# A mixture-of-experts and attention block on one core: a semaphore of its own for the down weights, a bank of its own for the last tile, and later assumed operands in the planner

## What was changed

- Loads of `Wd` count on semaphores `stage_d_in`, loads of `Wg` and `Wu` on `stage_in`. The copy of the first expert's gate and up weights (`sg 0`) waits for two loads and is one instruction of 128x1024 on ScalarE, where it was two of 128x512 (`sg 0`, `sgx`). VectorE's low parts stay two instructions.
- In the last block the down products of the last tile of rows go to a ring bank, and the last residual addition of 128x512 is two of 128x256, stored by two DMAs.
- The planner takes operands of `rec` as ready 1.5 us later and of `nm` 1.0 us later than its model gives, when it orders VectorE. `PERIOD`, the distance of attention groups in chunks, goes from 4.5 to 4.45, and the target of `sd 1` from 0.9 to 0.3.
- The matmuls ahead of the first transposes go from 16 to 13.

```diff
-WARM = 16
+WARM = 13
-M0, PERIOD = 27.6, 4.5
+M0, PERIOD = 27.6, 4.45
-        sd = (-8.85, 0.9)[e] if e < NWD else ...
+        sd = (-8.85, 0.3)[e] if e < NWD else ...
+LATE = {"rec": 1.5, "nm": 1.0}
...
-            t = max(free[e], ready[key] + (0.0 if e != "pe" or ...
+            t = max(free[e], ready[key] + (LATE.get(o["item"][0], 0.0) if e == "dve" else 0.0) + (0.0 if e != "pe" or ...
...
-            add("act", ("sg", 0), 0.55, ("sp", "ld", 0))
-            add("act", ("sgx",), 0.55, ("sp", "ld", 0), then=[("act", "xt", 0, 1)])
+            add("act", ("sg", 0), 1.0, ("sp", "ld", 0))
...
+                takes=("last",) if n == NCH - CB and i == QT - 1 else None)
...
-                        b_ = dn[i // 2][:, i % 2 * D:(i % 2 + 1) * D]
+                        apart = q == NBLOCK - 1 and i == QT - 1
+                        if apart and k == 0 and TURN["last",] > 0:
+                            pe.wait_ge(ra_free[BANK["last",]], TURN["last",])
+                        b_ = rbank(("last",))[:, 0:D] if apart else dn[i // 2][:, i % 2 * D:(i % 2 + 1) * D]
...
-                        act.wait_ge(stage_in[e % NSTAGE], 48 * (e // NSTAGE + 1))
+                        act.wait_ge(stage_in[e % NSTAGE], 32 * (e // NSTAGE + 1))
...
-                        act.wait_ge(stage_in[e % NSTAGE], 48 * (e // NSTAGE + 1))
+                        act.wait_ge(stage_d_in[e % NSTAGE], 16 * (e // NSTAGE + 1))
                         nc.scalar.activation(wd[e % NWD][:, :, 0:D], ...
...
-                        for m in range(2):
+                        for m in range(2 if q < NBLOCK - 1 else 1):
...
+                        if q == NBLOCK - 1:
+                            for i, sums_of in ((2, dn[1]), (3, rbank(("last",)))):
+                                dve.wait_ge(*((half_done, q + 2) if i == 2 else (down_done, CB * (q + 1))))
+                                xt = x_res[:, b * QT + i, :]
+                                nc.vector.tensor_tensor(xt, sums_of[:, 0:D], xt, ALU.add).then_inc(x_done, 1)
...
+                        for k, (i, size) in enumerate(((0, 2), (2, 2)) if q < NBLOCK - 1 else ((0, 2), (2, 1), (3, 1))):
```

More of the change, by code:

```diff
@@ L110, in schedule @@
         sg = (-9.46, -8.8, 0.4, 3.3, 5.2, 7.6, 9.3, 11.0)[e]
-        sd = (-8.85, 0.9)[e] if e < NWD else down[FT * (e - NWD) + FT - 1] + 0.42
+        sd = (-8.85, 0.3)[e] if e < NWD else down[FT * (e - NWD) + FT - 1] + 0.42
         put(sg, ("sg", e))
@@ L274, in earliest @@
             e = o["eng"]
-            t = max(free[e], ready[key] + (0.0 if e != "pe" or o["item"][1:2] == (0,) else MARGIN.get(o["item"][0], 0.0)))
+            t = max(free[e], ready[key] + (LATE.get(o["item"][0], 0.0) if e == "dve" else 0.0) + (0.0 if e != "pe" or o["item"][1:2] == (0,) else MARGIN.get(o["item"][0], 0.0)))
             if o["port"]:
@@ L370, in plan @@
         if e == 0:
-            add("act", ("sg", 0), 0.55, ("sp", "ld", 0))
-            add("act", ("sgx",), 0.55, ("sp", "ld", 0), then=[("act", "xt", 0, 1)])
+            add("act", ("sg", 0), 1.0, ("sp", "ld", 0))
             add("dve", ("sg", 0), 0.62, ("act", "sg", 0), port=True, then=[("dve", "ln", 0, 0)])
-            add("dve", ("sgx",), 0.62, ("act", "sgx"), port=True, then=[("dve", "xt", 0, 1)])
+            add("dve", ("sgx",), 0.62, ("act", "sg", 0), port=True, then=[("dve", "xt", 0, 1)])
         else:
@@ L422, in plan @@
         for i in range(QT):
-            add("pe", ("d", n, i), 0.355, *([("pool", "lo", n)] + ready if i == 0 else []))
+            add("pe", ("d", n, i), 0.355, *([("pool", "lo", n)] + ready if i == 0 else []),
+                takes=("last",) if n == NCH - CB and i == QT - 1 else None)
     for q in range(NBLOCK):
@@ L672, in build @@
         stage_in = [sem(f"stage_in{i}") for i in range(NSTAGE)]
+        stage_d_in = [sem(f"stage_d_in{i}") for i in range(NSTAGE)]
         consts = sem("consts")
@@ L833, in _ @@
                         w_hi, w_lo = wd[m % NWD][:, f, 0:D], wd[m % NWD][:, f, D:2 * D]
-                        b_ = dn[i // 2][:, i % 2 * D:(i % 2 + 1) * D]
+                        apart = q == NBLOCK - 1 and i == QT - 1
+                        if apart and k == 0 and TURN["last",] > 0:
+                            pe.wait_ge(ra_free[BANK["last",]], TURN["last",])
+                        b_ = rbank(("last",))[:, 0:D] if apart else dn[i // 2][:, i % 2 * D:(i % 2 + 1) * D]
                         h_hi, h_lo = (h[n % NHT][:, i * P:(i + 1) * P] for h in (ht_hi, ht_lo))
-                        mm(b_, h_hi, w_hi, start=k == 0 and i % 2 == 0, stop=False, skip_group_check=True)
+                        mm(b_, h_hi, w_hi, start=k == 0 and (i % 2 == 0 or apart), stop=False, skip_group_check=True)
                         mm(b_, h_hi, w_lo, start=False, stop=False, skip_group_check=True)
@@ L840, in _ @@
                             last.then_inc(down_done, 1)
-                        if k == CB - 1 and i == 1:
+                        if k == CB - 1 and (i == 1 or i == 2 and q == NBLOCK - 1):
                             last.then_inc(half_done, 1)
@@ L979, in _ @@
                         e = it[1]
-                        act.wait_ge(stage_in[e % NSTAGE], 48 * (e // NSTAGE + 1))
[L981 to L988, removed]
+                        act.wait_ge(stage_in[e % NSTAGE], 32 * (e // NSTAGE + 1))
+                        nc.scalar.activation(wgu_hi[:, e, :, :], stage[e % NSTAGE][:, :, 0:2 * F],
                                              ACT.Copy).then_inc(g_hi, 1)
@@ L1000, in _ @@
                         i = (E + k) % NSTAGE
-                        act.wait_ge(stage_in[i], 48 * ((E + k) // NSTAGE) + 32)
+                        act.wait_ge(stage_in[i], 32 * ((E + k) // NSTAGE + 1))
                         for w in range(2):
@@ L1220, in _ @@
                         else:
-                            dve.wait_ge(g_hi, e + 2)
+                            dve.wait_ge(g_hi, e + 1)
                             nc.vector.tensor_tensor(wgu_lo[:, e, :, :], stage[e % NSTAGE][:, :, 0:2 * F],
@@ L1224, in _ @@
                     if kind == "sgx":
-                        dve.wait_ge(g_hi, 2)
+                        dve.wait_ge(g_hi, 1)
                         nc.vector.tensor_tensor(halves_of(wgu_lo[:, 0, :, :], 1), halves_of(stage[0][:, :, 0:2 * F], 1),
@@ L1419, in _ @@
                         e = it[1]
-                        pool.wait_ge(g_hi, e + 2)
+                        pool.wait_ge(g_hi, e + 1)
                         nc.gpsimd.tensor_tensor(wgu_lo[:, e, :, :], stage[e % NSTAGE][:, :, 0:2 * F],
@@ L1468, in _ @@
                             sp.dma_start(stage[i][:, :, w * D:(w + 1) * D],
-                                         A[name][e].rearrange("(k p) f -> p k f", p=P)).then_inc(stage_in[i], 16)
+                                         A[name][e].rearrange("(k p) f -> p k f", p=P)
+                                         ).then_inc(stage_d_in[i] if name == "Wd" else stage_in[i], 16)
                     if kind == "la":
@@ L1552, in _ @@
                         b = q % BATCH
[L1553 to L1557, removed]
+                        for k, (i, size) in enumerate(((0, 2), (2, 2)) if q < NBLOCK - 1 else ((0, 2), (2, 1), (3, 1))):
+                            sp.wait_ge(x_done, 2 * q + k + 1)
+                            rows = out[b * T + i * P:b * T + (i + size) * P, :].rearrange("(i p) d -> p i d", p=P)
+                            sp.dma_start(rows, x_res[:, b * QT + i:b * QT + i + size, :]).then_inc(out_sem, 16)
+                sp.wait_ge(out_sem, 32 * BATCH + 16)
 def kernel(**inputs):
```

## What the kernel has to compute

```python
def ffn(x):                                   # E = 8 experts, F = 256
    weights = golden_weights(x, Wr, temperature)
    gate = einsum('btd,edf->betf', x, Wg)
    up = einsum('btd,edf->betf', x, Wu)
    h = silu(gate) * up
    e_out = einsum('betf,efd->betd', h, Wd)
    return einsum('bte,betd->btd', weights, e_out)

def attn(x):                                  # 16 heads of 16, causal softmax
    q, k, v = (split_heads(x @ W.T + b) for W, b in ((Wq, bq), (Wk, bk), (Wv, bv)))
    p = softmax(where(causal, -inf, q @ k.T / 4))
    return merge_heads(p @ v) @ Wo.T + bo

x = x + 0.5 * ffn(layernorm(x))
x = x + attn(layernorm(x))
x = x + 0.5 * ffn(layernorm(x))
```

## Where the time went without the edit

| what | before |
|---|---|
| device time, median of 3 | 744.22 us |
| the profiled execution: its time, its span | 745.51 us, 743.6 us |
| TensorE (PE) busy | 731.7 us, 98% |
| VectorE (DVE) / GpSimd (POOL) / ScalarE (ACT) busy | 471.7 / 416.6 / 348.7 us |
| mean granted clock of TensorE | 0.998 |
| TensorE waiting for the DMA `q_st<-mp`, one time | 2.0 us |
| VectorE waiting for the DMA `den<-ctx_rows`, 7 times | 13.3 us, longest 4.4 us |
| the first projection matmul of TensorE starts at | 11.38 us |

### One profiled run, no edit

How to read it: one execution, slowest core, us unless ns; L and a number is a source line. 1 busy time by engine, 2 the same in 40 slices (tenths; PEclk the granted TensorE clock), 3 DMA queues, 4 the chain that set the end, 5 groups by cost and what they waited for, 6 DMA issues and landing times.

```text
span 743.6 us, 13761 instructions
## 1 busy us (share of the span) xinstructions
PE 731.7 (98%) x4712; PEld 587.6 (79%) x4712; DVE 471.7 (63%) x1307; ACT 348.7 (47%) x663; POOL 416.6 (56%) x497
## 2 busy tenths in 40 slices
PE   7999999999999989999999999999999999999998
PEld 6888889877778767777777778777777778888887
DVE  5978855866566747778557757964658533563333
ACT  5456346254465534656445456454364552422322
POOL 2687484554663525844555853463554665646663
PEclk9999999999999999999999999999999999999999
DMA  8455224734233633324652423654322233223331
GB/s 284 161 181 176 84 92 123 191 113 139 76 106 115 170 104 96 112 92 130 173 151 57 136 83 108 161 138 146 118 70 97 87 111 110 85 73 130 112 101 56
DMA packets 69717, 90.20 MB, mean 121 GB/s; under 512 B 13200, under 2 KB 49424, under 8 KB 69648
## 3 DMA queue, kind: packets, MB, share of 16 engines
q1 hardware_dynamic: 67184, 88.75, 38.9%
q10 hardware_dynamic: 2464, 0.58, 0.4%
HBM read 72.10 MB, written 17.04 MB: 120 GB/s over the span
## 4 chain that ended last, share of the span: by engine, by line
PE 83%; DMA 4%; SPq 3%; DVE 2%; POOL 1%; issue 1%; ACT 1%; ACTq 0%; POOLq 0%; DVEq 0%
PE ra L814 14%; PE ra L816 13%; PE ra L815 13%; PE dn L836 7%; PE dn L837 7%; PE dn L838 7%; PE ra L935 4%; PE ra L919 4%; PE ra L947 4%; SPq L1519 2%; PE ra L775 2%; PE ra L895 1%; PE ra L908 1%; PE ra L897 1%; PE ra L896 1%; PE ra L910 1%
## 5 line engine op out<-in xcount | busy, mean ns | idle before, releaser
L1437 POOL TENSOR_TENSOR hid<-hid,wb 128x512 f32<-128x512 f32 x124 | 162.4, 1312 | 171.2 <-DVE hid L1291 160.4
L814 PE MATMUL ra<-xt_hi,wgu_hi 128*128 128x512 f32 x508 | 219.3, 432 | 0.1
L1441 POOL TENSOR_TENSOR ht_lo<-hid,ht_hi 128x512 fp32r<-128x512 f32 x124 | 162.3, 1311 | 98.8 <-ACT ht_hi L1057 98.6
L816 PE MATMUL ra<-xt_lo,wgu_hi 128*128 128x512 f32 x508 | 200.6, 395 | 0.0
L815 PE MATMUL ra<-xt_hi,wgu_lo 128*128 128x512 f32 x508 | 200.4, 394 | 0.0
L836 PE MATMUL dn<-wd,ht_hi 128*128 128x256 f32 x512 | 163.0, 318 | 0.7 <-POOL ht_lo L1441 0.7
L1283 DVE SCALAR_TENSOR_TENSOR hid<-hid,ra 128x512 f32<-128x512 f32 x125 | 85.6, 684 | 115.3 <-ACT hid L1049 114.5
L1343 DVE CUSTOM_DVE_ANT_0 junk<-ra,mask 128x128 bf16<-128x128 f32 (+3 forms) x256 | 115.1, 485 | 64.9 <-PE ra L919 62.8
L837 PE MATMUL dn<-wd,ht_hi 128*128 128x256 f32 x512 | 143.6, 281 | 0.0
L838 PE MATMUL dn<-wd,ht_lo 128*128 128x256 f32 x512 | 143.5, 280 | 0.0
L1057 ACT ACTIVATE ht_hi<-hid 128x512 fp32r<-128x512 f32 x124 | 78.0, 629 | 138.4 <-POOL hid L1437 111.0
(11 more groups left out here) (170 smaller groups left out, 807.6 us busy)
## 6 DMA issues: line engine op xcount, KB each, us to landing
wd<-wd_parts SPq DMA_DIRECT2D x56, 512.0 KB, 3.9
wb<-wts_rows SPq DMA_DIRECT2D x62, 256.0 KB, 3.9
qk_parts<-parts SPq DMA_DIRECT2D x32, 192.0 KB, 2.2
q_st<-qk_parts SPq DMA_DIRECT2D x96, 64.0 KB, 2.6
k_st<-qk_parts SPq DMA_DIRECT2D x96, 64.0 KB, 2.4
wd_parts<-wd SPq DMA_DIRECT2D x8, 512.0 KB, 3.8
ctx_rows<-cx SPq DMA_DIRECT2D x16, 256.0 KB, 2.7
stage<-in_Wg SPq DMA_DIRECT2D x8, 256.0 KB, 4.4
```

Source lines behind the costliest of these rows:

```text
L814: mm(b_, w_hi, xt_hi[q % 2][:, c, :], start=c == 0, stop=False)
L816: last = mm(b_, w_hi, xt_lo[q % 2][:, c, :], start=False, stop=c == KT - 1)
L1437: nc.gpsimd.tensor_tensor(tb, tb, wb[m % NWB][:, :], ALU.mult).then_inc(hw_done, 1)
L1441: nc.gpsimd.tensor_tensor(ht_lo[n % NHT][:, :], hidden(n)[:, :], f32(ht_hi[n % NHT][:, :]), ALU.subtract).then_inc(lo_done, 1)
```

## Expected

TensorE is busy 98% of the span, so only its idle time, lower clock or the two ends could be won. 744.2 - 3.7 - 0.2 + 0.2 = 740.5 us, plus a 0.5 us wait: 741.0 us, range 739.8 to 744.6.

## Timing with the edit

About level: a run takes 0.25% less time than it did.

The changed kernel takes 743.09 us (median of 16 runs, 742.48 to 743.95) against 744.86 us for the kernel before on the same chips (16 runs, 743.82 to 746.47). The ratio is 0.9975, with a 95% interval of 0.9968 to 0.9983: faster by 1.8 us, a quarter of a per cent. The prediction said 741.0 us from 744.22, thus 3.2 us less: the direction was right and 743.09 us lies in the stated range, but little more than half of the gain came. The profiled execution has a span of 741.4 us, 2.2 us under the 743.6 of before.

A forecast was written before the change was run, and what follows sets the result against it.

The forecast's parts named there:

- the hole: Mid-kernel stall: VectorE waits 4.42 us at `rec`, row maxima leave late, TensorE stands 2.01 us, then its clock drops.
- a lower clock: TensorE after its 2.01 us wait: 0.71, 0.50 and 0.94 of full speed over three 2 us stretches, losing 1.7 us.
- TensorE is busy 98% of the span: Whole kernel: the change can win only TensorE's idle time, time at a lower clock, or the two ends.
- VectorE stands 4.42 us for the softmax sums: Middle: VectorE waits at `rec`, subtraction `mt` waits behind it, row maxima leave late, and TensorE stands 2.01 us.
- The hole costs 3.7 us: Middle: 2.01 us of TensorE wait and 1.7 us of lower clock, all counted as won.
- The planner's later reciprocal: VectorE in the middle: other work goes ahead of `rec`, letting `mt` through; the assumed delay is 1.5 us.
- Some small wait: Somewhere in the new order: a small wait probably appears, adding 0.5 us.
- The head wins 0.2 us: Start: shorter warming lets first transposes start sooner, 0.2 us won; ScalarE's doubled copy takes up to 0.63 us more.
- The end loses 0.2 us: End: splitting the second addition doesn't shorten the 1.40 us chain; three stores replace two, 0.2 us lost for issue.

## Looking back

### Why the prediction missed the size

The main cause of the outcome: the gain is that of the re-planned attention order, in which the load of the late sums is issued 13 us earlier and neither VectorE nor TensorE waits for it there. It is 2.0 us in the median and not 3.7, as 3.7 us was the price of the hole in one execution, and 1.7 of it was a lower clock that most executions do not have. The kernel before with only the assumed delay and the group distance of the change takes 742.21 us against 744.20 (ratio 0.9971, 0.9960 to 0.9982). The changed kernel without these two takes 744.96 (ratio 1.0005, 0.9990 to 1.0019). The whole change has 0.9975 (0.9968 to 0.9983).

**TensorE is busy 98% of the span, so only its idle time, its clock and the two ends can be won.** Right. The middle of the changed kernel, from the first projection matmul to the first addition of the last block, is 725.92 us against 728.20, and idle time and clock in the traces explain 2.0 of these 2.3 us.

**VectorE stands 4.42 us for the softmax sums, the row-max subtraction waits behind it, and TensorE stands 2.01 us.** The mechanism was right. With these two items exchanged on VectorE and nothing else, the subtraction ran at 263.1 us and TensorE's wait at 270 us was gone. The Trainium skill, "TensorE: Matmul & The Clock Gate", section "Architectural detail: the array is 16× 32×32, not 1× 128×128", says that VectorE's queue is strictly first in, first out. The trace agrees: ScalarE had written the subtraction's operand by 263.4 us (0.25 us from 263.14), and it ran at 266.28, behind the reciprocal.

**The hole costs 3.7 us, and the change wins all of it.** This is the step that failed, by size, in two ways. First, the 3.7 us (2.01 idle and 1.7 of lower clock) came from one profiled execution of 745.51 us, over the median of 744.22. In a kernel with the same attention order and another start and end, the same wait was 0.59 us and the clock stayed up, and of 75 other executions of the kernel before only four had a mean granted clock as low as the profiled one (0.998 or less). Second, behind the hole stood a wait that it hid. With the pair exchanged, TensorE waited 1.57 us at 285 us, ahead of the output projection, and the time was 743.72 us against 744.10 (ratio 0.9994, 0.9981 to 1.0008). With the hole shrunk to 0.59 us that same wait was 1.13. In this order the hole could only be won down to the next chain that was late.

**The planner's later reciprocal puts other VectorE work ahead of it, which lets the subtraction through.** At the hole this did not happen. In the changed kernel the reciprocal stands ten items earlier in VectorE's list, runs at 255.82 us in place of 266.11 and does not wait, and the subtraction comes twelve items behind it. What moved is the load of its sums on SyncE: it is issued at 249.13 us in place of 261.96, with 12 loads for the next batch ahead of it in place of 24. The assumed delay alone did the same at the hole (load at 252.63, the reciprocal three items earlier); over all groups it took VectorE's wait for the sums from 13.3 us to 0.4, but it gained 0.8 us (743.36 against 744.20, ratio 0.9988, 0.9975 to 1.0000). The group distance, which the prediction gave no term, left that wait at 13.9 us and gained 0.7 us alone (ratio 0.9992, 0.9981 to 1.0004), in an order that issues this load at 248.28 us. Neither alone is clear of noise; both together gained 2.0 us. That a later reciprocal is not good by itself was shown bluntly: all 16 placed three items later gave 760.37 us (ratio 1.0218), with 10.8 us of waits at the output projections. Nor is an earlier load: with that one load moved forward alone the hole was gone, but loads for the next batch came late (a wait of 1.44 us of TensorE), and the kernel took 746.50 us against 745.14 (ratio 1.0024).

**Some small wait will appear, 0.5 us.** Too small. The trace after has 0.58 us at 25 us, 1.32 us at 43 us for the low part of an expert's down weights, 1.00 us at 254 us and 0.28 us at 260 us, 3.2 us together. Before, the waits outside the hole and the head were 0.25, 0.48, 0.42 and 0.33 us, 1.5 us together. So 3.7 us went and 1.7 us net came, which leaves 2.0 of the 2.3 us that the middle lost. The 1.9 us of the first two belong to the new start: with the old start and the same attention order they are not there, and the middle of the trace is 1.5 us shorter (724.42 us). The times do not show a cost of that size. Each against the kernel before in its own comparison, the old start has a gain of 2.0 us and the new one 1.8, which is within the noise, and the new start and end alone have 0.8 us more than before, with an interval that holds 1. So the start's waits are seen in the traces, and what they cost in the median is open, and so is which part of the start makes them. To put the earlier target of the second expert's down part back is no repair: alone it made the changed kernel 750.34 us (ratio 1.0091).

**The head wins 0.2 us.** In the two traces it lost 0.1 us: the first projection matmul starts at 11.46 us against 11.38. The copy that no longer waits for the down weights started 0.46 us earlier, but 0.43 of that comes from an earlier instruction whose load landed sooner; before the change the copy started 0.04 us behind ScalarE's last DMA issue, as the prediction had it. And the copy does not set the start of the head: in both traces the first transposes follow the last warming matmul without idle time. Over more executions three fewer may still win something: with 16 that first matmul started between 11.02 and 12.64 us in seven traces (mean 11.74), with 13 between 11.01 and 11.46 in three (mean 11.21). That would be 0.5 us, from few traces, and no run tested it alone.

**The end loses 0.2 us.** It lost nothing and won nothing: from the first of the last additions to the end both traces have 4.0 us. VectorE's chain went from 1.40 us to 0.69 + 0.41 + 0.41, overlapping to 1.35. The additional issue did cost time: the issue of the last store ended 2.1 us behind the start of the first addition in place of 1.8. But from there to the end it took 1.9 us in place of 2.2, with half the bytes in the last store. The two parts were not tried apart.

### What to carry to other kernels

Price a hole by several executions, and see whether its clock term is in the others at all; then look behind it before you count it in full: ask which chain would have been late next if this one had been on time. In this program of fixed orders on five engines, planning all queues anew gained 2.0 us, while each of three moves of single items or of one kind of item only chose another chain to be late. And look in the new order at what became of the late item before you say why it is on time: here its load had moved, not the work around it. When one change has several parts, try the part that touches another stage by itself, since a gain in one stage can hide a cost in another; and compare such parts by their ratios to a kernel that ran beside both, since the median of the kernel before went from 744.10 to 745.14 us between these comparisons.

### What the runs showed of the hardware

The time that the warming matmuls take changes from run to run by 1.4 us, more than three of the sixteen take (3/16 of 5.26 to 6.71 us is 1.0 to 1.3 us). These are the head rows of TensorE in three traces: after the change (13 `ident` matmuls, 26 records), in the kernel with one pair exchanged (16, 32 records), and in the kernel with all reciprocals three items later (16, 32 records).

```profile
4.07 5.78 PE L882 MATMUL ra<-ident 128*128 128x128 f32 x26 [4.07 <-POOL minus L1389]
```

```profile
4.13 5.26 PE L879 MATMUL ra<-ident 128*128 128x128 f32 x32 [4.13 <-POOL minus L1388]
```

```profile
4.32 6.71 PE L881 MATMUL ra<-ident 128*128 128x128 f32 x32 [4.32 <-POOL stage_r L1391]
```

In the first two, 26 of them took longer than 32 did. In the trace after, their median is 421 ns and the shortest 317; with one pair exchanged the median is 275 ns and the shortest 274. The granted clock stands at 1.00 in the profile's rows all along, so these rows don't show the change of speed that the durations do. The Trainium skill, "TensorE: Matmul & The Clock Gate", section "What's actually happening", says that the point at which the clock rises varies from run to run. The spread between 5.26 and 6.71 us agrees, though no row here shows that the clock is what makes it.
